# Attention begun behind the first batch's queries; the later batches' queries computed in halves inside the attention loop

## The edit

- PE takes the mask's flag behind `keys(1, 1)`, then does the keys of batches 2 and 3, then branches. The queries of batch 0, and the transposes for the queries of batches 2 and 3, are now inside the branch, in both bodies.
- The queries of batches 1 to 3 are made in halves (two quads, into bank 7 of PSUM) at six places of the loop, units 0 to 4, by PE, ACT and DVE. The first half of batch 1 comes in step 1 of unit 0.
- `shift(0)` waits for the last query columns instead of for all four `qa`.
- ACT copies the first queries before the columns of batches 2 and 3 and the hi part of "m2", and calls an exponential on one column behind them.
- DVE does the last two `key_lo` behind `query_lo(0)`, and `query_columns_lo` of 2 and 3 behind the maxima of unit 0.
- POOL's six parts of the router go from before the first `shift_rows` into the loop, one a unit.

```diff
--- before.py
+++ after.py
@@ -36,6 +36,8 @@
 BIG = 61440.0
 
 GU_ORDER = [(pair + i, t) for pair in range(0, B, 2) for t in range(TILES) for i in range(2)]
+HALF_AT = {(0, 1): (1, 0), (0, 3): (1, 1), (1, 3): (2, 0), (2, 3): (2, 1), (3, 3): (3, 0), (4, 3): (3, 1)}
+HALVES = [(b, half) for b in range(1, B) for half in range(2)]
 ONEHOT_PAIRS = (0, 0, 2, 3)
 ONEHOT_AT = {(QUADS * B - 2, 0): (0, 0), (QUADS * B - 2, 2): (0, 1), (QUADS * B - 1, 0): (1, 0), (QUADS * B - 1, 2): (1, 1)}
 PAIRS = NE // 2
@@ -548,8 +550,6 @@
             for n in range(KRING):
                 separated_keys(n)
             pool.wait_ge(sig["kz_ready"], KRING)
-            for step in range(6):
-                router_part(step)
             shift_rows(0)
             shift_rows(1)
             for n in range(B * QUADS):
@@ -559,6 +559,8 @@
                     pool.wait_ge(sig["spread"], n + 3)
                     separated_keys(n + KRING)
                     pool.wait_ge(sig["kz_ready"], n + KRING + 1)
+                if n < 6:
+                    router_part(n)
                 if n in POOL_ROOTS:
                     rstd_of(LN_MOE, POOL_ROOTS.index(n))
                     rows_shift(LN_MOE, POOL_ROOTS.index(n))
@@ -756,12 +758,17 @@
             query_columns(1)
             for b in range(1, B):
                 key_hi(b, 1)
-            split_hi("m2")
+            act.wait_ge(sig["q_mm"], 1)
+            nc_act(qh[:, 0].rearrange("p h n -> p (h n)"), pair(0).rearrange("p a n -> p (a n)"), ACT.Copy)\
+                .then_inc(sig["qa_hi"], 1)
             query_columns(2)
             query_columns(3)
-            for b in range(B):
-                act.wait_ge(sig["q_mm"], b + 1)
-                nc_act(qh[:, b].rearrange("p h n -> p (h n)"), pair(b).rearrange("p a n -> p (a n)"), ACT.Copy)\
+            split_hi("m2")
+            nc_act(silu_junk[:, :], all_masked[:, 0:1], ACT.Exp)
+
+            def query_half(b, half):
+                act.wait_ge(sig["q_mm"], 2 + HALVES.index((b, half)))
+                nc_act(qh[:, b, 2 * half:2 * half + 2].rearrange("p h n -> p (h n)"), ps[:, 7, :], ACT.Copy)\
                     .then_inc(sig["qa_hi"], 1)
 
             def out_copy(m):
@@ -816,6 +823,8 @@
                         act.wait_ge(sig["pv"], (head - PRING) // 4 + 1)
                     nc_act(pt[:, head % PRING].rearrange("p t n -> p (t n)"), ps[:, 2 + head % 2, :], ACT.Exp,
                            scale=DK ** -0.5).then_inc(sig["probs"], 1)
+                    if (n, k) in HALF_AT:
+                        query_half(*HALF_AT[n, k])
                     if tail_at(n, k):
                         tail_act(*tail_at(n, k))
                     if 0 <= tail_place(n, k)[0] < B - 1 and tail_place(n, k)[1] == TAIL_ROWS:
@@ -1206,16 +1215,18 @@
             key_lo(1, 1)
             att_rows(2)
             att_rows(3)
-            key_lo(2, 1)
-            key_lo(3, 1)
-            query_columns_lo(2)
-            query_columns_lo(3)
 
             def query_lo(b):
-                dve.wait_ge(sig["qa_hi"], b + 1)
+                dve.wait_ge(sig["qa_hi"], 1)
                 V.scalar_tensor_tensor(qa[:, b].rearrange("p h n -> p (h n)"), qh[:, b].rearrange("p h n -> p (h n)"),
                                        c("lo_q"), pair(b).rearrange("p a n -> p (a n)"), ALU.mult, ALU.add)\
                     .then_inc(sig["qa_ready"], 1)
+
+            def query_half(b, half):
+                dve.wait_ge(sig["qa_hi"], 2 + HALVES.index((b, half)))
+                V.scalar_tensor_tensor(qa[:, b, 2 * half:2 * half + 2].rearrange("p h n -> p (h n)"),
+                                       qh[:, b, 2 * half:2 * half + 2].rearrange("p h n -> p (h n)"),
+                                       c("lo_q"), ps[:, 7, :], ALU.mult, ALU.add).then_inc(sig["qa_ready"], 1)
 
 
             def head_max(n, i):
@@ -1228,12 +1239,12 @@
 
 
             query_lo(0)
-            query_lo(1)
+            key_lo(2, 1)
+            key_lo(3, 1)
             for k in range(4):
                 head_max(0, k)
-                if k == 1:
-                    query_lo(2)
-            query_lo(3)
+            query_columns_lo(2)
+            query_columns_lo(3)
             for k in range(4):
                 head_max(1, k)
 
@@ -1628,14 +1641,11 @@
             down(3)
             query_turned(0)
             query_turned(1)
-            for b in range(1, B):
-                keys(b, 1)
-            query_turned(2)
-            query_turned(3)
+            keys(1, 1)
             pe.wait_ge(sig["flag_ready"], 3)
             general = pe.value_load(flag_i[0:1, 0:1], min_val=0, max_val=B * T * T)
-            pe.wait_ge(sig["w_lo_pool"], 5)
-            pe.wait_ge(sig["zeros_ready"], 2)
+            keys(2, 1)
+            keys(3, 1)
 
             def queries(b):
 
@@ -1646,12 +1656,26 @@
                     ins = column_bias(dst, "bq", k)
                 ins.then_inc(sig["q_mm"], 1)
 
+            def query_half(b, half):
+
+                pe.wait_ge(sig["cols_ready"], nth(C_QUERY, b))
+                if (b, half) != HALVES[0]:
+                    pe.wait_ge(sig["qa_ready"], 1 + HALVES.index((b, half)))
+                for i in range(2):
+                    k = 2 * half + i
+                    dst = ps[:, 7, i * T:(i + 1) * T]
+                    product(dst, lambda a: w("wq", a)[:, k * P:(k + 1) * P], lambda j: colsA[:, j, b], stop=False)
+                    ins = column_bias(dst, "bq", k)
+                ins.then_inc(sig["q_mm"], 1)
+
             def scores(n, i, masked):
 
                 b, quad = divmod(n, QUADS)
                 t, pair_of = divmod(i, 2)
                 if n == 0 and i == 0:
                     pe.wait_ge(sig["qa_ready"], 1)
+                if quad % 2 == 0 and b and i == 0:
+                    pe.wait_ge(sig["qa_ready"], 2 + HALVES.index((b, quad // 2)))
                 if i == 0:
                     pe.wait_ge(sig["kz_ready"], n + 1)
                 if 4 * n + i >= 2:
@@ -1712,6 +1736,8 @@
                 if step < TILES:
 
                     pe.wait_ge(sig["oT"], 2 * b + 2)
+                    if step == 0 and b == 0:
+                        pe.wait_ge(sig["qa_ready"], 1 + len(HALVES))
                     if step == 0 and 1 <= b < B - 1:
                         pe.wait_ge(sig["ohT"], b)
                     if step == 0 and b == B - 1:
@@ -1776,14 +1802,18 @@
 
             def attention(masked):
 
+                pe.wait_ge(sig["w_lo_pool"], 5)
+                queries(0)
+                query_turned(2)
+                query_turned(3)
+                pe.wait_ge(sig["zeros_ready"], 2)
+                pe.wait_ge(sig["resmask"], 2)
                 for k in range(4):
                     scores(0, k, masked)
-                    if k < 2:
-                        queries(2 + k)
                 for k in range(4):
                     scores(1, k, masked)
                     if k == 1:
-                        pe.wait_ge(sig["qa_ready"], B)
+                        pe.wait_ge(sig["cols_ready"], nth(C_QUERY, B - 1))
                         shift(0)
                 for n in range(B * QUADS):
                     for k in range(4):
@@ -1802,9 +1834,6 @@
                     weighted_values(B * QUADS - 1, t)
 
 
-            for b in range(2):
-                queries(b)
-            pe.wait_ge(sig["resmask"], 2)
             with pe.If(general > 0):
                 attention(True)
             with pe.Else():
```

## What the kernel has to compute

```python
def _L1_xattn_ref(query, key, value, mask, Wq, bq, Wk, bk, Wv, bv, Wo, bo):
    q = _split_heads(query @ Wq + bq)
    k = _split_heads(key @ Wk + bk)
    v = _split_heads(value @ Wv + bv)
    scores = jnp.einsum('bhqd,bhkd->bhqk', q, k) / jnp.sqrt(jnp.float32(DK))
    scores = jnp.where(mask[:, None, :, :] == 0, jnp.float32(-1000000000.0), scores)
    p_attn = jax.nn.softmax(scores, axis=-1)
    x = jnp.einsum('bhqk,bhkd->bhqd', p_attn, v)
    x = x.transpose(0, 2, 1, 3).reshape(query.shape[0], -1, D)
    return x @ Wo + bo
...
x = x + _L0_xattn_ref(_layernorm(x, axis=-1), ctx_1024, ...)
x = x + _L0_ffn_ref(_layernorm(x, axis=-1), ...)
x = x + _L1_xattn_ref(_layernorm(x, axis=-1), ctx_1024, ctx_1024, mask_BxSxS2_ik1, ...)
x = x + _L1_ffn_ref(_layernorm(x, axis=-1), ...)
```

## Where the time went without the edit

| | us |
|---|---|
| median of 3 runs | 234.07 (232.18 to 234.46) |
| span of the profiled execution | 230.1 |
| PE busy | 187.6 (82%) |
| DVE busy | 174.6 (76%) |
| ACT busy | 135.3 (59%) |
| POOL busy | 111.3 (48%) |
| chain that ended last | PE 43%, DVE 26%, POOL 10%, issue 9%, ACT 9% |

### One profiled run, no edit

The page is one execution under the profiler, slowest core; times in us unless marked ns, Lnnn a source line. Parts: engine busy times, 40 slices in busy tenths (PEclk is TensorE's granted clock), DMA queues, the critical chain, the costliest instruction groups (busy, mean ns, idle before and its releaser), DMA issues.

```text
span 230.1 us, 4748 instructions
## 1 busy us (share of the span) xinstructions
PE 187.6 (82%) x1750; PEld 134.4 (58%) x1750; DVE 174.6 (76%) x455; ACT 135.3 (59%) x271; POOL 111.3 (48%) x202
## 2 busy tenths in 40 slices
PE   0399776899676489576899999999887998999993
PEld 0178555689543188354344544544554896798882
DVE  4579898799979898958967887987754858629642
ACT  2235663965988566633977778878795275252200
POOL 8130595995479733884256887787122024000000
PEclk9999999999988769999999999999999999999999
DMA  5997013000000000000000000000000000000000
GB/s 158 361 351 319 3 34 152 1 0 3 1 3 0 0 0 3 0 6 0 3 1 3 1 3 0 1 3 0 3 1 3 0 0 4 0 3 23 26 23 23
DMA packets 4461, 8.75 MB, mean 38 GB/s; under 512 B 514, under 2 KB 3026, under 8 KB 4052
## 3 DMA queue, kind: packets, MB, share of 16 engines
q1 hardware_dynamic: 3636, 7.78, 9.3%
q10 hardware_dynamic: 800, 0.63, 0.9%
HBM read 7.89 MB, written 0.52 MB: 37 GB/s over the span
## 4 chain that ended last, share of the span: by engine, by line
PE 43%; DVE 26%; POOL 10%; issue 9%; ACT 9%; DMA 3%; SPq 1%; POOLq 0%; DVEq 0%; ACTq 0%
PE ps L1388 38%; PE ps L1397 4%; DVE stats L857 3%; POOL gate_pt L542 3%; DMA wf<-weights_dram 3%; POOL rstd L410 2%; DVE mx L1226 2%; DVE hid_xm L1016 2%; DVE moments L863 2%; ACT gate_pt L817 1%; POOL y L444 1%; DVE amax L1091 1%; POOL w L423 1%; DVE gate_pt L1085 1%; DVE ka_mem L1057 1%
## 5 line engine op out<-in xcount | busy, mean ns | idle before, releaser
L1226 DVE TENSOR_REDUCE mx<-ps 128x2 f32<-128x512 f32 x64 | 41.9, 685 | 9.6 <-PE ps L1388 9.4
L817 ACT ACTIVATE gate_pt<-ps 128x512 f32<-128x512 f32 x64 | 36.5, 603 | 9.5 <-PE ps L1388 9.4
L1388 PE MATMUL ps<-w,hid_xm 128*128 128x256 f16 (+1 forms) x288 | 28.7, 255 | 0.5 <-DVE hid_xm L1016 0.5
L542 POOL TENSOR_SCALAR gate_pt<-ka_mem 32x256 f16<-32x256 f16 x64 | 25.6, 400 | 4.4 <-POOL rstd L410 0.2
L1388 PE MATMUL ps<-gate_pt,half_c 128*128 128x512 f16 x64 | 24.2, 380 | 2.9 <-POOL gate_pt L542 1.6
L1388 PEld LDWEIGHTS ps<-w,hid_xm 128*128 128x128 f16 x288 | 24.5, 98 | 2.9 <-POOL w L423 0.7
L1388 PE MATMUL ps<-qb,gate_pt 128*128 128x256 f16 x128 | 24.7, 275 | 0.2 <-ACT gate_pt L817 0.2
L1388 PE MATMUL ps<-gate_pt,hid_xm 128*32 128x256 f32 x256 | 20.2, 390 | 0.9 <-ACT gate_pt L817 0.9
L1388 PEld LDWEIGHTS ps<-qb,gate_pt 128*128 128x128 f16 x128 | 9.8, 97 | 14.9 <-issue 7.9
L410 POOL TENSOR_TENSOR rstd<-vareps,halfs 128x2 f32<-128x2 f32 (+1 forms) x17 | 14.9, 879 | 1.4
L407 POOL TENSOR_SCALAR vareps<-moments 128x2 f32<-128x2 f32 (+1 forms) x17 | 5.3, 309 | 20.9 <-DVE moments L863 20.2
(11 more groups left out here) (222 smaller groups left out, 501.7 us busy)
## 6 DMA issues: line engine op xcount, KB each, us to landing
stage<-weights_dram SPq DMA_DIRECT2D x2, 1024.0 KB, 10.7
wf<-weights_dram SPq DMA_DIRECT2D x4, 256.0 KB, 8.5
wf<-mask_dram SPq DMA_DIRECT2D x1, 1024.0 KB, 4.8
eb_oT<-ffw_dram SPq DMA_DIRECT2D x1, 768.0 KB, 8.2
ctx_in<-ctx_rows_dram ACTq DMA_DIRECT2D x4, 128.0 KB, 5.4
x_in<-x_dram SPq DMA_DIRECT2D x4, 128.0 KB, 2.9
gate_pt<-ctx_cols_dram SPq DMA_DIRECT2D x1, 512.0 KB, 8.5
out_dram<-ctx_in SPq DMA_DIRECT2D x4, 128.0 KB, 1.7
```

The lines of the kernel that those rows point to most:

```text
L542: ins = nc.gpsimd.tensor_scalar(kz[part, n % KRING, k], ka[part, b, quad], 1.0, 0.0, ALU.mult, ALU.add)
L817: nc_act(pt[:, head % PRING].rearrange("p t n -> p (t n)"), ps[:, 2 + head % 2, :], ACT.Exp, scale=DK ** -0.5).then_inc(sig["probs"], 1)
L1226: V.tensor_reduce(mx[:, b, head:head + 2, t], score_bank(4 * n + i).rearrange("p (h n) -> p h n", h=2), AX.X, ALU.max).then_inc(sig["smax" ...
L1388: return nc.tensor.matmul(dst, lhsT, rhs, start=start, stop=stop, skip_group_check=True)
```

## A guess before measuring

PE alone was taken to bound the loop from 114.27 us; ahead of it, query copies, query sums and row maxima. -4.5 + 1.7 + 3.5 - 0.5 = +0.2 us; leaning slightly good, it predicted 233.8 us, range 231.3 to 236.2.

## Measured

The kernel now needs 1.2% more time.

The changed kernel takes 236.34 us (median of 4 runs, 235.63 to 238.31) against 233.40 for the kernel before on the same chip: ratio 1.0125, 95% interval 1.0075 to 1.0175. Measured again later against 19 runs of the kernel before it came out at 1.0075 (1.0023 to 1.0126), with a median of 234.96 us. The ratios leave out runs more than 1.5% above the fastest of the same kernel, which in the repetition are 7 of the 19 of the kernel before and none of the 10 of the changed one; over all of them the medians are 234.22 and 234.96 us, 0.3% apart. So the change brings no gain, and what it costs is small, 0.3 to 1.25% by these measurements.

What follows compares the result with a forecast made beforehand.

Steps and rivals of the forecast that it cites:

- The start of the loop comes 4.5 us earlier: Ahead of the loop: unit 1's maxima no longer queue behind query sums of batches 1 to 3, ending near 106.7 us, 4.5 earlier.
- The wait of 1.57 us that was to stay "at the branch": At the branch ahead of the loop: PE's wait of 1.57 us stays, only in another place.
- Unit 0 takes 4.4 us instead of 2.7: Loop's unit 0: two dependent halves with trips over ACT and DVE replace four maxima as what sets it; 1.7 us lost.
- The queries of batches 2 and 3, made in four halves in units 1 to 4, cost 3.0 us net on a full PE: Units 1 to 4: four halves fall on a full PE, 3.5 us lost, of which perhaps 0.5 vanishes.
- small gaps: Units 1 to 4: perhaps 0.5 us of the halves' 3.5 us vanishes in small gaps.
- PE's clock: PE's work ahead of and in the loop: the prediction has no clock term and prices the work without one.
- The slower way, 236.5 us by held-up maxima and exponentials and a spread delayed by POOL's router: Units 0 to 4: halves hold up maxima and exponentials, router steps delay a spread, some 2.5 us; slower by over 1%: 0.16.
- The early load of the exponential's table helps: Exponential's table loaded early: a reason to lean slightly to the good side, with no size given.

## Afterwards

### Why the prediction was wrong

The prediction said that the time would hardly move (233.8 us, 231.3 to 236.2), as 4.5 us won ahead of the attention loop would be given back by the halves of the queries inside it. Measured were 236.34 us, 1.25% more, and 0.75% more in a repetition with more runs.

The main cause of the outcome is that query work moved from PE's idle time to where PE is the bound. Unit 0 of the attention loop grew from 2.66 to 5.17 us, and the rest up to the first step of the tail (the work that follows a batch's attention) from 15.39 to 19.09, together 6.2 us, against 5.1 us won ahead of them. What failed in the prediction is the price of this work inside the loop: it was put at 1.7 us in unit 0 and 3.0 behind it, 4.7 in all. Of the missing 1.5 us, 0.8 are the price of a halved clock, a term that the prediction put at nothing, and 0.7 are the halves in units 1 to 4, where nothing vanished in gaps. Without the clock's 0.8 us, 5.4 us stand against 5.1.

- **The start of the loop comes 4.5 us earlier.** Right, and a little more: from the last root of the attention's norm to the spread of unit 1 the time fell from 17.71 to 12.62 us, by 5.1. The wait of 1.57 us that was to stay "at the branch" is put down to POOL's keys by its row, and was 0.63 us behind DVE in a second profile of the kernel before. The changed kernel waited 1.45 us ahead of its first query product for nothing that the profile shows.
- **Unit 0 takes 4.4 us instead of 2.7.** This step failed, in its size. It took 5.17. With PE kept busy by 42 meaningless products and the clock whole, the same unit took 4.39, in two variants. The difference, 0.8 us, is the price there of the halved clock. The trip of the two halves over PE, ACT and DVE is real also: with the queries of batch 1 put back ahead of the loop the unit took 3.03 us, and the ratio to the kernel before was 1.0020 and not 1.0075 (the intervals overlap).
- **The queries of batches 2 and 3, made in four halves in units 1 to 4, cost 3.0 us net on a full PE.** Right in mechanism, too small in size: it was 3.7 us. The spreads of units 3 to 7 came 0.8 us further apart each, about 3.2 in all, and another 0.5 us was lost between the spreads of units 2 and 3, for which no run isolates a cause. The 0.5 us that the prediction let vanish in small gaps did not vanish. With the six query products of each of these halves left out, and ACT's and DVE's work kept, 2.32 of the 2.6 us that they were estimated at came back. So PE's work is the price there, not the trips.
- **PE's clock.** The forecast priced all PE work at full clock, from the one profile of the kernel before, and never put that in question; this term, set to nothing, failed. The change left PE busy for only 1.94 of 5 us between 100 and 105 us (3.43 before), and from 105 to 110 us it was granted 0.50, the 1.2 GHz level; the same in a repetition. Filling the idle time with useless products, in the body of the branch that runs, held 1.00. From the first scores to the tail that kernel took 30.28 us and not 31.25 and 31.14, so 0.9 us or 0.4% are the clock's by the traces. Its ratio to the kernel before was 0.9985 (0.9941 to 1.0029) against 1.0075 (1.0023 to 1.0126), 0.9% less; the half of this that the traces do not show may be scatter, the more so as the profiled execution of that kernel had a longer wait at the branch (3.18 us in place of 1.45). The same products in both bodies of the branch made the kernel slower, 1.0217, with a second stall of 2.49 us inside the queries. Nor is idle time all that decides: the kernel before was 2.93 us busy from 105 to 110 us and kept 1.00 behind it in one profile, while in the other it was 3.77 us busy there and had 0.68 from 110 to 115 us. The Trainium skill, in "TensorE: Matmul & The Clock Gate", section "HAM oscillation — how this bites in real kernels", describes idle gaps of PE after which the array runs at half rate; the trace of the changed kernel agrees, with 0.50 behind the idle stretch.
- **The slower way, 236.5 us by held-up maxima and exponentials and a spread delayed by POOL's router.** The time came near this number, but not by this way. Behind unit 0 PE never stands for them: of its products from 108 to 136 us one shows a wait, 0.69 us for the sum of batch 1's first half at 112.69 us, and PE is busy for 4.91 of 5 us from 115 us on and for 5.00 from 120. The longest router step there did delay one spread, by 0.2 us: the row maxima ended at 117.54 us, the step (second row below, its start 116.14) held POOL until the spread at 117.75, and PE took that spread at 119.04 without a wait.

```profile
114.28 1.78 POOL L544 TENSOR_SCALAR gate_pt<-ka_mem 32x256 f16<-32x256 f16 x4
116.14 1.64 POOL L510 TENSOR_TENSOR wnorm<-wnorm,roots 128x8 f32<-128x8 f32 x1
117.75 0.37 POOL L531 TENSOR_SCALAR spread<-mx 128x16 f16<-128x16 f32 x2
```

- **The early load of the exponential's table helps.** The load took place in ACT's idle time (1.28 us at 102.46 us) and the first exponential did not wait for it. No run isolates it; it can be worth at most the 0.3 us that the first exponential was late in the kernel before, whose table load ran from 109.60 to 110.88 us while its scores were there at 110.57.
- **The range.** 236.34 us lies 0.14 us above it, and the repetition's 234.96 inside. 2.56 us of the difference between the first two profiles came from ahead of the change, where both kernels are the same: the kernel after had a clock of 0.66 at 35 to 40 us and that one profile of the kernel before had 1.00. A second profile of the kernel before had 0.52 at 40 to 45 us and low stretches at 95 to 105 us too, so it needed 37.46 us from the root to the tail where the first needed 35.76 and the changed kernel 36.88. Whether the changed kernel falls low ahead of the change more often is not shown. Nineteen runs of the kernel before went from 231.5 to 237.7 us. The profile that the prediction was built on lay near the low end (span 230.1 us). The Trainium skill, in "TensorE: Matmul & The Clock Gate", section "What's actually happening", says that the clock's monitor runs freely and does not start anew with the kernel, so that the place where the clock changes varies; the two profiles of the kernel before agree.

What stays open: how much of the first measured 2.9 us is chance. The repetition says 1.8 us by its ratio and 0.7 us by the medians of all runs, the stretch from root to tail 1.1 us by the first profile of the kernel before and 0.5 us the other way by the second.

### What to carry to other kernels

Work that moves from an engine's idle time into a loop where that engine is the bound was paid in full here, however early the loop began; add up the idle time of the bounding engine over the whole stretch before and after, and if it does not shrink, expect no gain. When the move makes TensorE's remaining idle time one long piece, look at the granted clock behind it: a gap that lies ahead of the chain's densest part can cost more than its own length, and it can pay to leave the work in the gap. And take the clock from several executions, not from one profile.

### What the runs showed of the hardware

Behind a branch that it takes, PE stood still for nothing that the profile shows, and the length differed between kernels that differ little. The queue that brings instructions moved one packet shortly ahead of the branch in the changed kernel, and PE stood 1.45 us before the first product behind it (1.69 in its repetition). In three variants it moved two packets there, one right behind the other, and PE stood 3.03 us (query products of four halves left out) and 3.18 and 3.19 us (useless products added). With these added in both bodies it stood 2.49 us more only four products on, with another packet at 98 us. The instruction queue of that kernel from 90 to 104 us (packets, MB, share of 16 engines):

```profile
q8 instruction: 4, 0.07, 2.7%
```

and of the changed kernel in the same window:

```profile
q8 instruction: 2, 0.03, 0.9%
```

That the packets are what PE waits for is not shown: the packet of the changed kernel moved between 94.5 and 95 us, before PE stood still (95.68 to 97.13 us), and no run changed only the place of the code. The Trainium skill, in "Runtime: NRT & Kernel Launch", section "Instruction fetch mechanics", says that instructions come in blocks of 16 KiB and that a taken branch out of the blocks at hand waits for a fetch of its target; the trace agrees in the size (15 packets, 0.25 MB in the whole kernel after), and a stall at the branch is there, though its cause is only argued.

Useless products that keep the array busy made a kernel no slower and perhaps faster: 42 of them, some 4.6 us of PE at 0.11 us each, in idle time of the body that runs, held the clock at 1.00 and went with 0.9% less time by the ratio. In both bodies of the branch the same products went with 1.4% more than the changed kernel (1.0217 against 1.0075).
